# dt folded into the stencil's columns, epsilon into the statistics, and five pieces of work reordered, in a four-layer sequence kernel

## What was changed

Six edits:

- `derivative_sum` is gone. The columns' part `w` is now built as f + dt * (columns), by a new factor w = 1 + dt * gc from ScalarE (`centre_factor`) and by `scalar_tensor_tensor` with dt in place of the two additions; `euler_step` is then one pass, l1_ps * dt + w.
- Epsilon is in the statistics: `stats` gets a third group of three numbers, with count 0, mean 0 and sum of squares H * eps, set once; `bn_aggr` reads 9 numbers, and the addition of epsilon on GpSimd is gone for layers 0 and 2.
- `stencil_rows` makes `p_plus` and `p_minus` ahead of the columns' operands and ahead of `x2_low`.
- On VectorE the order is now: split of xT and two chunks of wi, layer 0's residual and statistics, `hidden_low`, then the last two chunks.
- On ScalarE the edge copies always stand behind the first half of the split, ahead of `x3_transposed`.
- `gelu_down` stands ahead of `normalise(3)` and `gelu_b`.

```diff
@@ GpSimd: fills, inverse_deviation
+                nc.gpsimd.memset(stats[k][:, :, 6:8], 0.0).then_inc(fills, 1)
+                nc.gpsimd.memset(stats[k][:, :, 8:9], H * eps).then_inc(fills, 1)
...
-                nc.gpsimd.tensor_tensor(veps[k][:], mv[k][:, :, 1], eps_sb[k][:], ALU.add).then_inc(done, 1)
                 nc.gpsimd.tensor_tensor(mean_neg[k][:], mv[k][:, :, 0], minus_one[:], ALU.mult).then_inc(done, 1)
-                pool.wait_ge(done, base + 1)
-                nc.gpsimd.tensor_tensor(rstd[k][:], veps[k][:], minus_half[:], ALU.pow).then_inc(done, 1)
-                pool.wait_ge(done, base + 3)
+                nc.gpsimd.tensor_tensor(rstd[k][:], mv[k][:, :, 1], minus_half[:], ALU.pow).then_inc(done, 1)
+                pool.wait_ge(done, base + 2)
@@ ScalarE
+            def centre_factor(at):
+                if not at.on:
+                    return
+                if isinstance(at.n, int) and at.n == 0:
+                    act.wait_ge(grid_step, GRID_STEPS)
+                    act.wait_ge(rows_loaded, 48)
+                wait(act, final_step, at.n)
+                nc.scalar.activation(w[:], gc[:], ACT.Identity, bias=one_sb[:], scale=dt_sb[:, bass.ds(at.n, 1)]
+                                     ).then_inc(factor_act, 1)
...
                 gelu_h(l0, range(2, 4))
                 if is_step(j, odd, 2):
                     normalise(0, ln0)
+                centre_factor(ln0)
                 sums(ln3)
...
-                early = is_step(j, odd, 2) or is_step(j, odd, 3)
-                if early:
-                    set_edges_aside(ln0)
                 split(new, range(CHUNKS // 2))
+                set_edges_aside(ln0)
                 x3_transposed(l3)
                 split(new, range(CHUNKS // 2, CHUNKS))
                 gelu_a(l2)
-                if not early:
-                    set_edges_aside(ln0)
+                gelu_down(l3)
                 normalise(3, ln3)
-                gelu_down(l3)
                 gelu_b(l2)
@@ VectorE
-                nc.vector.tensor_tensor(f_new[:], l1_ps[:], w[:], ALU.add).then_inc(final_step, 1)
...
-                nc.vector.scalar_tensor_tensor(f_new[:], f_new[:], dt_sb[:, bass.ds(at.n, 1)], f[:], ALU.mult, ALU.add
+                nc.vector.scalar_tensor_tensor(f_new[:], l1_ps[:], dt_sb[:, bass.ds(at.n, 1)], w[:], ALU.mult, ALU.add
                                                ).then_inc(final_step, 1)
...
+            def stencil_columns(at):
+                base, dt_n = PREP_STEPS * at.n + PREP_ROWS, dt_sb[:, bass.ds(at.n, 1)]
+                nc.vector.tensor_tensor(uv[:, 0], guv[:, 0], f[:], ALU.mult).then_inc(prep_step, 1)
+                nc.vector.tensor_tensor(uv[:, 1], guv[:, 1], f[:], ALU.mult).then_inc(prep_step, 1)
+                dve.wait_ge(factor_act, at.n + 1)
+                nc.vector.tensor_tensor(w[:], w[:], f[:], ALU.mult).then_inc(prep_step, 1)
...
+                nc.vector.scalar_tensor_tensor(w[:, :, 1:H - 1], uv[:, 0, :, 2:H], dt_n, w[:, :, 1:H - 1],
+                                               ALU.mult, ALU.add).then_inc(prep_step, 1)
...
-                    stencil_products(ln0)
+                    stencil_rows(ln0)
                     if not is_step(j, odd, 3):
                         x2_low(l2)
-                    stencil_operands(ln0)
+                    stencil_columns(ln0)
...
                 if new.on:
-                    split(new)
+                    split(new, range(CHUNKS) if not ln0.on else range(2))
...
                     residual(0, l0, o_ps, x_sb[l0.buf])
-                if ln0.on and new.on:
-                    hidden_low(l2)
                 if l0.on:
                     statistics(0, l0)
                     mean_variance(0, l0)
+                if ln0.on and new.on:
+                    hidden_low(l2)
+                    split(new, range(2, CHUNKS))
@@ TensorE, rows_of_stencil
-                wait(pe, final_step, FINAL_STEPS * (at.n - 1) + FINAL_READ)
+                wait(pe, final_step, at.n)
```

More of the change, by code:

```diff
@@ L72 @@
 LN_STEPS, LN_RESID, LN_STATS = {0: 7, 2: 7, 3: 2}, 1, {0: 5, 2: 5, 3: 1}
-PREP_STEPS, PREP_ROWS = 19, 15
-FINAL_STEPS, FINAL_READ = 2, 1
-RSTD_STEPS, MEAN3 = {0: 4, 2: 4, 3: 5}, 1
+PREP_STEPS, PREP_ROWS = 19, 10
+RSTD_STEPS, MEAN3 = {0: 3, 2: 3, 3: 5}, 1
 SPLIT_STEPS = 1 + CHUNKS
@@ L135, in program @@
         per_h, minus_per_h = sb("per_h", [P, ST]), sb("minus_per_h", [P, ST])
-        eps_sb = {k: sb(f"eps{k}_sb", [P, ST]) for k in (0, 2, 3)}
+        eps3_sb, one_sb = sb("eps3_sb", [P, ST]), sb("one_sb", [P, 1])
         index_in = sb("index_in", [1, 3 * B], I32)
@@ L156, in program @@
         r = {k: sb(f"r{k}", [P, ST, H]) for k in (0, 2, 3)}
-        stats = {k: sb(f"stats{k}", [P, ST, 6]) for k in (0, 2, 3)}
+        stats = {k: sb(f"stats{k}", [P, ST, 9]) for k in (0, 2, 3)}
         mv = {k: sb(f"mv{k}", [P, ST, 2]) for k in (0, 2, 3)}
@@ L162, in program @@
         shift = {k: sb(f"norm_shift{k}", [P, ST]) for k in (0, 2, 3)}
-        veps = {k: sb(f"veps{k}", [P, ST]) for k in (0, 2, 3)}
+        veps3 = sb("veps3", [P, ST])
         rstd = {k: sb(f"rstd{k}", [P, ST]) for k in (0, 2, 3)}
@@ L229, in program @@
         prep_step, final_step, drain_step = sem("prep_step"), sem("final_step"), sem("drain_step")
+        factor_act = sem("factor_act")
         split_step = sem("split_step")
@@ L236, in program @@
         sp_passed, dve_passed, pool_passed = sem("sp_passed"), sem("dve_passed"), sem("pool_passed")
-        INDEX_STEPS, GRID_STEPS, FILLS = 10, 7, 8
+        INDEX_STEPS, GRID_STEPS, FILLS = 10, 7, 13
         def wait(eng, s, value):
@@ L388, in _ @@
             nc.gpsimd.memset(zero_sb[:], 0.0).then_inc(fills, 1)
+            nc.gpsimd.memset(eps3_sb[:], EPS3).then_inc(fills, 1)
+            nc.gpsimd.memset(one_sb[:], 1.0).then_inc(fills, 1)
             for k, eps in ((0, EPS0), (2, EPS2), (3, EPS3)):
-                nc.gpsimd.memset(eps_sb[k][:], eps).then_inc(fills, 1)
+                nc.gpsimd.memset(stats[k][:, :, 6:8], 0.0).then_inc(fills, 1)
+                nc.gpsimd.memset(stats[k][:, :, 8:9], H * eps).then_inc(fills, 1)
             pool.wait_ge(fills, FILLS)
@@ L402, in inverse_deviation @@
                 wait(pool, norm_act[k], ST * at.n)
-                nc.gpsimd.tensor_tensor(veps[k][:], mv[k][:, :, 1], eps_sb[k][:], ALU.add).then_inc(done, 1)
                 nc.gpsimd.tensor_tensor(mean_neg[k][:], mv[k][:, :, 0], minus_one[:], ALU.mult).then_inc(done, 1)
-                pool.wait_ge(done, base + 1)
-                nc.gpsimd.tensor_tensor(rstd[k][:], veps[k][:], minus_half[:], ALU.pow).then_inc(done, 1)
-                pool.wait_ge(done, base + 3)
+                nc.gpsimd.tensor_tensor(rstd[k][:], mv[k][:, :, 1], minus_half[:], ALU.pow).then_inc(done, 1)
+                pool.wait_ge(done, base + 2)
                 nc.gpsimd.tensor_tensor(shift[k][:], mean_neg[k][:], rstd[k][:], ALU.mult
-                                        ).then_inc(done, RSTD_STEPS[k] - 3)
+                                        ).then_inc(done, RSTD_STEPS[k] - 2)
             def mean3(at):
@@ L425, in inverse_deviation3 @@
                 wait(pool, square3_act, ST * (at.n + 1))
-                nc.gpsimd.tensor_tensor(veps[3][:], square3[:], per_h[:], ALU.mult).then_inc(done, 1)
+                nc.gpsimd.tensor_tensor(veps3[:], square3[:], per_h[:], ALU.mult).then_inc(done, 1)
                 pool.wait_ge(done, base + 2)
-                nc.gpsimd.tensor_tensor(veps[3][:], veps[3][:], eps_sb[3][:], ALU.add).then_inc(done, 1)
+                nc.gpsimd.tensor_tensor(veps3[:], veps3[:], eps3_sb[:], ALU.add).then_inc(done, 1)
                 pool.wait_ge(done, base + 3)
-                nc.gpsimd.tensor_tensor(rstd[3][:], veps[3][:], minus_half[:], ALU.pow).then_inc(done, 1)
+                nc.gpsimd.tensor_tensor(rstd[3][:], veps3[:], minus_half[:], ALU.pow).then_inc(done, 1)
                 pool.wait_ge(done, base + 4)
@@ L578, in relu @@
                     return
-                act.wait_ge(final_step, FINAL_STEPS * (at.n + 1))
+                act.wait_ge(final_step, at.n + 1)
                 wait(act, ln_step[2], LN_STEPS[2] * (at.n - 2) + LN_RESID)
                 nc.scalar.activation(x2[at.buf][:], f_new[:], ACT.Relu).then_inc(relu_act, 1)
+            def centre_factor(at):
[7 more added lines that the diff above has]
+                                     ).then_inc(factor_act, 1)
             def x2_high(at):
@@ L773, in statistics @@
                 for s in range(ST):
-                    nc.vector.bn_stats(stats[k][:, s], r[k][:, s]).then_inc(done, 1)
+                    nc.vector.bn_stats(stats[k][:, s, 0:6], r[k][:, s]).then_inc(done, 1)
             def mean_variance(k, at):
@@ L808, in drained_statistics @@
                 for s in range(ST):
-                    nc.vector.bn_stats(stats[3][:, s], r[3][:, s]).then_inc(drain_step, 1)
```

(52 more changed lines are left out.)

## The computation

```python
# layer 0, weights of expert itok_B_0_7
h = gelu(x @ Wi + bi)                       # 256 -> 1024
r = h @ Wo + bo + x
f = (r - mean(r)) * rsqrt(var(r) + 1e-12) * gamma + beta
# layer 1: advection and diffusion by finite differences along rows and columns
df = -(grad_rows(A0 f) + grad_cols(A1 f)) + 0.5 * (grad2_rows(B0 f) + grad2_cols(B1 f) + mixed(B2 f))
x2 = max(f + df * dt[sample], 0)
# layer 2: one of three MLPs by itok_B_0_2; the third has one matmul stage more
y2 = layernorm(x2 + mlp(x2), eps=1e-5) * gamma + beta
# layer 3: adapter 256 -> 64 -> 64 -> 256 of expert itok_B_0_15
out = layernorm(y2 + up(expert(gelu(down(y2)))), eps=1e-5) * gamma + beta
```

## Where the time went without the edit

| | before |
|---|---|
| time, median of 3 runs | 417.81 us (417.2 to 418.04) |
| profiled execution: its time / span in the trace | 419.05 us / 417.1 us |
| TensorE matmuls busy | 374.0 us (90%) |
| VectorE (DVE) busy | 336.0 us (81%) |
| ScalarE busy | 253.3 us (61%) |
| GpSimd busy | 184.5 us (44%) |
| mean granted TensorE clock | 0.979 of full |
| `veps` addition on GpSimd (L403) | 34 times, mean 0.475 us |
| `rstd` power on GpSimd (L406) | 34 times, mean 0.918 us |
| one ACT pass over 128x512 (x2T_hi, L588, in the stage from 231.26 us) | 0.60 us |

### One profiled run, no edit

The page is one execution under the profiler, slowest core; times in us unless marked ns, Lnnn a source line. Parts: engine busy times, 40 slices in busy tenths (PEclk is TensorE's granted clock), DMA queues, the critical chain, the costliest instruction groups (busy, mean ns, idle before and its releaser), DMA issues.

```text
span 417.1 us, 9055 instructions
## 1 busy us (share of the span) xinstructions
PE 374.0 (90%) x2342; PEld 325.7 (78%) x2343; DVE 336.0 (81%) x736; ACT 253.3 (61%) x617; POOL 184.5 (44%) x285
## 2 busy tenths in 40 slices
PE   7897595999999899999999999999999999969880
PEld 6886484979888798879798979797988989757650
DVE  0368899898869998999995898989894958895563
ACT  1532564566748595858586585858582865735651
POOL 0103170516346473737370646465553716553542
PEclk9899998999999999999999999999999999998996
DMA  6996594829278675858695559595865713332524
GB/s 209 342 353 199 183 340 105 265 43 295 33 238 145 221 163 225 157 198 179 185 200 155 130 119 266 118 259 125 256 128 227 143 15 41 69 51 34 82 26 102
DMA packets 43727, 69.07 MB, mean 166 GB/s; under 512 B 9267, under 2 KB 35891, under 8 KB 39603
## 3 DMA queue, kind: packets, MB, share of 16 engines
q1 hardware_dynamic: 30194, 55.39, 37.5%
q0 software_dynamic: 12784, 12.32, 24.6%
q10 hardware_dynamic: 720, 1.00, 0.7%
HBM read 64.48 MB, written 4.19 MB: 165 GB/s over the span
## 4 chain that ended last, share of the span: by engine, by line
PE 34%; DVE 29%; issue 12%; DMA 8%; ACT 7%; POOL 6%; SPq 2%; DVEq 1%; ACTq 0%; POOLq 0%
PE o_ps L1029 8%; PE h_ps L1001 7%; PE l2o_ps L1001 4%; DMA x_sb<-in_rows 4%; PE l2h_ps L1079 4%; DVE stats L774 3%; ACT r L542 3%; DMA p_plus<-edges 3%; POOL rstd L406 3%; PE l2h_ps L1001 3%; DVE r L768 2%; DVE wi_lo L833 2%; DVE f L797 2%; PE l_ps L1139 2%; DVE p_minus L889 2%
## 5 line engine op out<-in xcount | busy, mean ns | idle before, releaser
L1029 PE MATMUL o_ps<-wo_sb,hT 128*128 128x256 f32 x512 | 115.4, 379 | 2.4 <-DVE f L797 2.3
L1029 PEld LDWEIGHTS o_ps<-wo_sb,hT 128*128 128x128 f32 x512 | 95.0, 190 | 14.5 <-issue 2.8
L542 ACT ACTIVATE r<-r,norm_shift,rstd 128x256 f32<-128x256 f32 x96 | 52.5, 594 | 87.0 <-POOL norm_shift L408 85.4
L403 POOL TENSOR_TENSOR veps<-mv,eps_sb 128x2 f32<-128x2 f32 x34 | 16.2, 475 | 178.6 <-DVE mv L781 178.3
L1001 PE MATMUL h_ps<-xT_hi,wi_lo 128*128 128x256 f32 x256 | 74.2, 290 | 7.1 <-ACT hT L573 4.4
L1001 PE MATMUL h_ps<-xT_lo,wi_hi 128*128 128x256 f32 x256 | 73.1, 286 | 0.0
L1001 PE MATMUL h_ps<-xT_hi,wi_hi 128*128 128x256 f32 x256 | 73.1, 286 | 0.0
L573 ACT ACTIVATE hT<-h_ps,wo_sb 128x256 f32<-128x256 f32 x128 | 53.1, 469 | 18.2 <-PE h_ps L1001 12.0
L1001 PEld LDWEIGHTS h_ps<-xT_hi,wi_lo 128*128 128x128 f32 x256 | 49.5, 193 | 8.9 <-issue 6.7
L1001 PEld LDWEIGHTS h_ps<-xT_hi,wi_hi 128*128 128x128 f32 x256 | 49.6, 194 | 0.0
L1001 PEld LDWEIGHTS h_ps<-xT_lo,wi_hi 128*128 128x128 f32 x256 | 49.5, 193 | 0.1
(11 more groups left out here) (132 smaller groups left out, 896.7 us busy)
## 6 DMA issues: line engine op xcount, KB each, us to landing
wo_sb<-in_wo SPq DMA_DIRECT2D x15, 1028.0 KB, 7.1
wi_sb<-in_wi SPq DMA_DIRECT2D x15, 1024.0 KB, 4.9
xT_sb<-in_xT SPq DMA_DIRECT2D x16, 256.0 KB, 2.8
x_sb<-in_x SPq DMA_DIRECT2D x16, 256.0 KB, 6.3
rows_sb<-in_rows SPq DMA_DIRECT2D x16, 256.0 KB, 7.0
x_sb<-in_rows POOLq DMA_DIRECT2D x16, 256.0 KB, 8.0
x<-in_rows POOLq DMA_DIRECT2D x16, 256.0 KB, 5.9
y<-in_rows POOLq DMA_DIRECT2D x15, 256.0 KB, 6.4
```

Source lines behind the costliest of these rows:

```text
L542: nc.scalar.activation(r[k][:, s], r[k][:, s], ACT.Identity, bias=shift[k][:, s:s + 1], scale=rstd[k][:, s:s + 1]).then_inc(norm_act[k], 1)
L1029: mm = nc.tensor.matmul(o_ps[:, s, :], hT[at.buf][:, it, s * P:(s + 1) * P], wo_sb[at.buf][:, it * H:(it + 1) * H], start=(it == 0), stop= ...
```

## Measured

The edit cost 0.53% of the run time.

The changed kernel takes 421.22 us, median of 20 runs (417.9 to 424.4), against 418.74 us for the kernel before, median of 20 runs (417.2 to 421.33). The ratio is 1.0053, with a 95% interval of 1.0034 to 1.0073: slower by half a per cent, where 409 us had been forecast. The ratio leaves out the slowest run of the changed kernel (424.4 us), which lies more than 1.5% above its fastest.

The account below looks back on a forecast made before the run. The prediction took a 16-sample pipeline bounded by TensorE in long-branch stages and by VectorE's closing loop in the others. From 417.8 us it took 8 for about ten short stages and 1 for filling and draining: 409 us, range 404.5 to 414.5.

Parts of the forecast that it names:

- cover for the loop through GpSimd and ScalarE: VectorE's list: hB_lo and two wi_lo passes placed behind the statistics, keeping VectorE busy meanwhile; the 0.8 us should vanish.
- the 0.8 us wait in front of f: VectorE's wait for statistics, GpSimd's rstd and ScalarE's normalise: 11.7 us over 15 stages, some 0.8 us each, expected to vanish.
- Earlier edges: Earlier edge copies on ScalarE take away part of TensorE's 8.7 us wait for the edge transfer, mostly microseconds already counted.
- The rival that was named: ScalarE's new pass between gelus, or late wi_lo passes and wi load, delay TensorE 0.2 to 0.3 us per stage: 421 us; slower 0.06.
- some ten short stages at 0.8 us each: Stages without a long-branch layer-2 sample: up to 1.4 us possible, 0.8 us allowed because of TensorE's own work; 8 us together.
- nothing for the long ones: Stages whose layer-2 sample takes the long branch: TensorE has no idle time, statistics ahead save little; counted 0.
- GpSimd's part of that loop: GpSimd between VectorE's statistics and ScalarE's normalise: one operation of 0.475 us taken out of the loop.
- a full TensorE in one stage: In long stages VectorE's 28.9 us wait for hB_hi was said to cost nothing while TensorE is full.
- The other half of the rival: ScalarE's new pass of about 0.6 us between two gelus might make TensorE wait; part of the 0.06 chance of slower.
- the removed pass: VectorE: one whole pass of 0.686 us taken out in each stage, while the pass with dt stays.

## Review

### Why the prediction was wrong

The prediction was 409 us, between 404.5 and 414.5; the kernel took 421.22 us.

**Main cause.** The last two `wi_lo` passes were put behind `hB_lo`, which waits for `hB_hi`. They are the last readers of the wi buffer, so the next loads of xT and wi start late, and start together with the accumulating transfer into y; that one then lands after 10.0 us in the median instead of 6.4. SyncE, which works in order, waits for it before it stores y and before it issues the edge rows that TensorE needs. TensorE stands idle for them, up to 3.83 us at once, and in the stage followed it goes on at half clock for some 5 us. With these two passes alone put back the changed kernel took 408.83 us; in the kernel before, the same reordering of VectorE's list alone made 418.89 into 425.78 us; and with the passes left late but the edge transfer ahead of the store in SyncE's list, the changed kernel took 408.41 us. On the same chip the changed kernel itself took 421.42 us.

**The step that failed: cover for the loop through GpSimd and ScalarE.** The prediction put the passes behind the statistics down as cover for GpSimd and ScalarE, and counted the 0.8 us wait in front of f as saved. The wait did go, from 11.7 to 2.7 us in all. What was not followed was whom these two passes release: not only TensorE's hidden products but a buffer, hence 1.3 MB of loads (xT and wi), hence the order of everything behind them in SyncE's queue. SyncE's wait for `wi_lo` went from 20.6 to 79.0 us.

**Earlier edges, a second failure in the same step.** The prediction counted the earlier edge copies on ScalarE as a gain, part of the 8.7 us that TensorE waited for the transfer. The copies did come early, but a copy is not a transfer: in the stage followed they ended at 131.44 us and SyncE issued the transfer at 135.59 us, behind a store and three small loads. The total wait became 10.7 us, in fewer and longer pieces. Beside the four long ones (1.95 to 3.83 us) the granted clock fell to 0.50, and its mean was 0.951 against 0.979.

**The rival that was named.** The prediction had named a way to 421 us: `wi_lo` passes behind the late `hB_hi`, the load of wi behind those, TensorE waiting 0.2 to 0.3 us in each of 15 stages, and nothing gained by the rest. It was given a chance of 6%. Its first two links were right. That its time is the measured one is luck: the rest of the change gained 10 us, the late passes cost 12.6 us, and TensorE's waits were a few long ones. Wi itself does arrive in time: after the start nothing waits long for it. The missing link was the queue that loads, store and edges share.

**What the rest of the change was worth.** Without the late passes the changed kernel took 408.83 us, and 409 had been forecast for the whole; but that sum came out by errors that cancel. The forecast had some ten short stages at 0.8 us each and nothing for the long ones. The seven short stages became 0.42 us shorter each (21.26 to 20.84 us), and the four long ones 1.22 us (25.67 to 24.45). That makes 7.8 us (7 x 0.42 and 4 x 1.22); the rest came in the first stages and in draining.

- The wait in front of f, which was to vanish, is 10.6 us in 11 places in this kernel, against 11.7 in 15 before: 0.72 us in a steady short stage, where it had been 0.62. The pass that was taken out of VectorE had stood between the statistics and f, so it had been cover itself, and `hB_lo` only took its place. In the changed kernel it was the two late passes that covered the wait.
- GpSimd's part of that loop became some 0.2 us shorter (2.06 to 1.86 us in one short stage), not 0.475: with the addition of epsilon gone, the two operations that had taken 0.19 and 0.69 us took 0.48 and 1.14 us, and the third 0.20 instead of 0.72.
- In a long stage f had waited for `hB_hi`, `hB_lo`, statistics, GpSimd and ScalarE in a row. With the statistics ahead of `hB_lo`, it took 2.47 us from the start of `hB_lo` to f (225.24 to 227.71) instead of 5.15 (228.66 to 233.81). TensorE is full in both long stages, but with 157 matmuls instead of 171; the short stage behind it has 143 instead of 130, and there TensorE had been idle for 1.3 us. So a full TensorE in one stage did not mean that an earlier f was worth nothing.
- TensorE's wait for the edges fell from 8.7 to 0.2 us. In the steady stages the edge copies end 10.6 to 11.5 us after the start of f, where they ended 12.6 to 14.1 us after it before. The prediction had counted this as mostly the same microseconds as the rest.

How the 10 us divide among the edits was not shown by a run.

**ScalarE's pass and the dearer passes.** The other half of the rival, the factor pass between two gelus, did no harm that can be seen: it is in the kernel that took 408.83 us. It is dearer than the 0.6 us assumed (0.812 us), and VectorE lost only 5.5 us of work and not the 11.0 us of the removed pass. Each of the two additions with dt takes 0.745 to 0.748 us where the plain ones took 0.678 and 0.688 us, and `bn_aggr` 178 instead of 166 ns; these two account for some 2.9 us. The small addition with dt to `w` at the border takes 222 ns instead of 159, and one of the small passes on `dq` 290 instead of 154 ns, another 3 us; other passes became shorter or longer by 1 to 2 us each with their new places, and were not traced further.

**What stays open.** The kernel with the passes put back and the one with the edges first reach nearly the same time by different stages (short ones of 20.84 and 20.78 us, long ones of 24.45 and 25.09 us); that the two sums agree is not explained. How much of the loss is idle time and how much the clock was not separated by a run. The traces give an estimate: between the kernel with the passes put back and the changed one the span grows by 15.1 us (406.5 to 421.6), of which 8.6 us are TensorE's busy time with the same 2342 matmuls (370.6 to 379.2), and 6.5 us idle time. In the one stage timed it was 3.83 us of idle time and 2.4 us of slow work, of which the stage as a whole lost 3.5 us against the same stage with the passes put back. The profiled execution of the changed kernel (423.23 us) is one of its longer ones, so its losses are somewhat above those of the median run.

### What to carry to other kernels

Before you move an operation back, list all that its semaphore releases, buffers for loads among it, and then read what stands behind those loads in the queue that issues them. In a queue that runs in order, put the small transfer that a matmul waits for ahead of stores and of loads for later stages; here that was worth 13.0 us once the loads were late, and nothing that could be seen while they were early. A removed wait is saved time only if its cover delays nobody else, and a pass that is removed may have been cover.

### What the runs showed of the hardware

- After 3.83 us of idle time TensorE went on at a granted clock of 0.50 (1.2 GHz): a pair of edge matmuls took 0.85 us instead of 0.43, and the sequence up to the next hidden product took 6.63 us instead of 4.19.
- The transfers of the edges (1 KB each) took 1.7 us in the median, at most 3.4, in the kernel before. In the kernel with late loads and the edges first they took 3.1 us, at most 6.2; the longest was issued at 130.27 us, 8.8 us after the load of x's rows, which took 10.4 us in the median.
- The accumulating transfer of 256 KB into y took 6.4 us in the median in the kernel before, where it was issued 3.6 us after a load of 1 MB in the stage read, and 10.0 us in the changed kernel, where it was issued 0.4 us after it.
- ScalarE's pass of 128x512 with scale and bias read from tiles (the factor `w`) took 0.812 us in the mean; its copies of the same size took 0.61 to 0.64 us.
